# Attention with experts: ten of sixteen chunks are normalised inside attention, and the residual is scattered in expert order

### Which function is being tuned?

```python
xn = layernorm(x)                                        # [32, 256, 128]
allowed = (col <= row) & (row - col < 32)
attn = softmax(where(allowed, q @ k.T / sqrt(8), -inf))  # q, k, v = xn @ W.T + b
attention = (attn @ v) @ Wo.T + bo

logits = xn @ w_router.T                                 # 16 experts, the best one of them
inputs_e = sigmoid(logits_e) * mask_e * xn
expert = (up * silu(gate)) @ down_proj[e]                # gate, up = split(inputs_e @ gate_up_proj[e])
shared = silu(xn @ w_gate.T) * (xn @ w_up.T) @ w_down.T
out = x + attention + shared + expert
```

### What does the change do?

Only chunks 0 to 5 are normalised, turned and routed before attention. Chunks 6 to 15 are done one for each of batches 0 to 9: statistics and normalisation on VectorE, four transposes and four router matmuls on TensorE through the shared PSUM banks, the copies and the store on ScalarE. The routing moves to batches 10 to 13, and all of GpSimd's scatters and the loads of the experts' weights to pairs 7 and later. The rows to be scattered are loaded from x again. The residual is no longer stored to `out`: 64 further indirect DMAs from GpSimd scatter it to `rest_keep` in expert order (beforehand filled with zeros by 10 stores). The expert stage loads a tile of it beside each tile of rows, VectorE adds the expert's result to it, and a plain indirect DMA writes `out` in place of the accumulating one. The expert stage waits for all the experts' weights and, before its first residual load, for all the residual scatters.

```diff
--- before.py
+++ after.py
@@ -58,8 +58,9 @@
...
+FIRST_CHUNKS = 6
+PREP_AT, LOGIT_AT = 4, 9
+EARLY_X = 10
...
-ROUTE_AT = [(0, 1), (0, 3), (0, 5), (0, 7), (0, 11), (0, 13), (1, 4), (1, 6), (1, 7), (1, 8), (1, 13),
-            (2, 1), (2, 3), (2, 7), (2, 11), (2, 13), (3, 4), (3, 7), (3, 12), (3, 15)]
-RANK_AT = (0, 15)
+ROUTE_AT = [(10, 1), (10, 3), (10, 5), (10, 7), (10, 11), (10, 13), (11, 4), (11, 6), (11, 7), (11, 8), (11, 13),
+            (12, 1), (12, 3), (12, 7), (12, 11), (12, 13), (13, 4), (13, 7), (13, 12), (13, 15)]
+RANK_AT = (10, 15)
+SCATTERS_FROM = 7
...
+    if FIRST_CHUNKS + n < PAIRS and j in (PREP_AT, LOGIT_AT):
+        uses.append(("prep" if j == PREP_AT else "logit", FIRST_CHUNKS + n, 0))
...
+        rest_dram = nc.dram_tensor("rest_keep", [SORTED * P, D], F32).ap()
...
-            def store_rest(i, step):
-
-                step.wait(sp, bo_added, i + 1)
-                sp.dma_start(out_by_chunk[i], x_res[:, i * PT:i * PT + PT, :]).then_inc(out_stored, 16)
-
+            for n in range(2):
+                sp.wait_ge(stacks_masked, n + 1)
+                stack_parts(n, plain)
             for i in (0, 1):
-                sp.wait_ge(xnT_stored[i], 16)
                 load_xnT(i, plain)
-            sp.wait_ge(stacks_masked, 2)
-            stack_parts(0, plain)
-            stack_parts(1, plain)
+            for c in range(EARLY_X, PAIRS):
+                load_x(c)
+            stack_max(0, plain)
             sp.wait_ge(stacks_masked, SLOTS)
             stack_parts(2, plain)
-            stack_max(0, plain)
-            for b in range(2):
-                sp.wait_ge(xnT_stored[b], 16 * (PAIRS // 2))
             stack_max(1, plain)
...
-                if i >= 1:
-                    store_rest(i - 1, step)
...
             by_tile = sorted_dram.rearrange("(s p) c -> s p c", p=P)
+            rest_by_tile = rest_dram.rearrange("(s p) c -> s p c", p=P)
 
             def load_row(s):
...
-            over_sorted(load_row)
...
+            def load_rest(s):
+                sp.dma_start(rest_ring[:, s % RING, :], rest_by_tile[s]).then_inc(rest_loaded[s % RING], 16)
+
+            for s in range(RING):
+                load_row(s)
+            sp.wait_ge(second_out, ITEMS * BATCHES)
+            for b in range(2):
+                sp.wait_ge(rest_sent[b], 16 * TILES // 2)
+            for s in range(RING):
+                load_rest(s)
+            for s in range(RING, SORTED):
+                load_row(s)
+                load_rest(s)
+
+
+            for s in range(SORTED - RING, SORTED):
+                sp.wait_ge(y_sent[s % RING], 16 * (s // RING + 1))
...
-            for g in range(2):
-                nc.gpsimd.tensor_copy(send[:, g, :, 0:D], x_res[:, g * PT:g * PT + PT, :]).then_inc(send_made, 1)
+            make_rstd(FIRST_CHUNKS)
...
-                    pool.wait_ge(send_made, 2)
-                if g >= 2:
-                    pool.wait_ge(sent[b], 16 * PT * (g // 2))
+                    load_send(0)
+                if g + 1 < PAIRS:
+                    load_send(g + 1)
+                pool.wait_ge(send_loaded[b], 16 * (g // 2 + 1))
                 for k in range(PT):
                     t = g * PT + k
-                    nc.gpsimd.tensor_scalar(send[:, b, k, 0:D], x_res[:, t, :] if g >= 2 else send[:, b, k, 0:D],
+                    nc.gpsimd.tensor_scalar(send[:, b, k, 0:D], send[:, b, k, 0:D],
...
+            def scatter_rest(i):
+
+                pool.wait_ge(bo_added, i + 1)
+                if i == 0:
+                    pool.wait_ge(rest_blanked, 16 * (SORTED // 8))
+                for t in range(i * PT, i * PT + PT):
+                    nc.gpsimd.indirect_dma_start(
+                        rest_dram, bass.IndirectOffsetOnAxis(slot[:, t:t + 1].bitcast(U32), 0),
+                        x_res[:, t, :], None, bounds_check=SORTED * P - 1, oob_is_err=False).then_inc(rest_sent[i % 2], 16)
...
-            next_expert = 0
+            next_scatter = next_rest = next_expert = 0
             for i in range(PAIRS):
-                if i >= 2:
-                    scatter(i)
                 if i >= 1:
                     add_bo(i - 1)
-                if i == 1:
-                    scatter(0)
-                    scatter(1)
-                while next_expert < min(EXPERTS, 2 * (i - 1)):
+                for c in (FIRST_CHUNKS + 2 * i + 1, FIRST_CHUNKS + 2 * i + 2):
+                    if c < PAIRS:
+                        make_rstd(c)
+                while next_scatter < min(PAIRS, 2 * (i - SCATTERS_FROM + 1)):
+                    scatter(next_scatter)
+                    next_scatter += 1
+                while i >= SCATTERS_FROM and next_rest < min(i, 3 * (i - SCATTERS_FROM + 1)):
+                    scatter_rest(next_rest)
+                    next_rest += 1
+                if i == SCATTERS_FROM:
+
+                    for b in range(2):
+                        pool.wait_ge(xnT_stored[b], 16 * (PAIRS // 2))
+                while next_expert < min(EXPERTS, 2 * (i - SCATTERS_FROM + 1)):
                     load_expert(next_expert)
                     next_expert += 1
             add_bo(PAIRS - 1)
-            pool.wait_ge(bo_added, PAIRS)
-            pool.dma_start(out_by_chunk[PAIRS - 1], x_res[:, TILES - PT:TILES, :]).then_inc(last_stored, 16)
-            pool.wait_ge(out_stored, 16 * (PAIRS - 1))
-            pool.wait_ge(last_stored, 16)
+            scatter_rest(PAIRS - 1)
 
             def send_back(s):
                 pool.wait_ge(y_done, s + 1)
                 nc.gpsimd.indirect_dma_start(
                     out, bass.IndirectOffsetOnAxis(ring[:, s % RING, D:D + 1].bitcast(U32), 0),
-                    e_y[:, s % 8, :], None, bounds_check=TOKENS - 1, oob_is_err=False,
-                    compute_op=ALU.add).then_inc(y_sent[s % 8], 16)
+                    rest_ring[:, s % RING, :], None, bounds_check=TOKENS - 1, oob_is_err=False).then_inc(y_sent[s % RING], 16)
...
-            act.dma_start(wr_sb[:, :], wr).then_inc(const_loaded, 16)
+            for dst, src in ((wq_sb[:, :], wq), (bq_sb[:, :], bq), (wk_sb[:, :], wk), (bk_sb[:, :], bk)):
+                act.dma_start(dst, src).then_inc(qk_loaded, 16)
...
+            def take_prep(c):
+                b = shared_wait_out(act, [("prep", c, 0), ("logit", c - 2, 0)], plain)
+                act.wait_ge(logits_out, min(c - 1, FIRST_CHUNKS))
+                act.wait_ge(xnT_stored[c % 2], c // 2 * 16)
+                act.activation(chunkT[c % 2], shared_bank[b][:, :], ACT.Copy).then_inc(shared_used[b], 1)
+
+            def store_prep(c):
+                shared_wait_used(act, [("prep", c, 0)], plain)
+                act.dma_start(xnT_dram[c], chunkT[c % 2]).then_inc(xnT_stored[c % 2], 16)
+
+            def take_late_logits(c):
+                b = shared_wait_out(act, [("logit", c, 0)], plain)
+                act.activation(logits[:, c * PT:c * PT + PT, :], shared_bank[b][:, 0:PT * E].rearrange("p (t e) -> p t e", e=E),
...
+                    if FIRST_CHUNKS + n < PAIRS:
+                        if j == PREP_AT:
+                            take_prep(FIRST_CHUNKS + n)
+                        if j == PREP_AT + 1:
+                            store_prep(FIRST_CHUNKS + n)
+                        if j == LOGIT_AT:
+                            take_late_logits(FIRST_CHUNKS + n)
...
+                    if 2 <= n < 4 and j % 3 == 0 and (6 * (n - 2) + j // 3) < SORTED // 8:
+
+                        part = 6 * (n - 2) + j // 3
+                        act.dma_start(rest_dram[part * 8 * P:(part + 1) * 8 * P, :].rearrange("(p r) c -> p r c", p=P),
+                                      blank[:, 0:D].unsqueeze(1).to_broadcast([P, 8, D])).then_inc(rest_blanked, 16)
...
+            def turn_late(c):
+                b = shared_open(pe, ("prep", c, 0), plain)
+                pe.wait_ge(xn_by_vector, c - FIRST_CHUNKS + 1)
+                for k in range(PT):
+                    last = nc.tensor.transpose(shared_bank[b][:, k * P:(k + 1) * P], xn[c % 2][:, k, :], ident)
+                last.then_inc(shared_out[b], 1)
...
+            def route_late(c):
+                b = shared_open(pe, ("logit", c, 0), plain, after=[("prep", c, 0)])
+                for k in range(PT):
+                    last = nc.tensor.matmul(shared_bank[b][:, k * E:(k + 1) * E], chunkT[c % 2][:, k * P:(k + 1) * P],
+                                            wr_sb[:, :], start=True, stop=True)
...
-            for c in range(PAIRS):
-                turn_chunk(c)
-                if c >= 1:
-                    route_chunk(c - 1)
-                if c == 1:
-                    pe.wait_ge(weights_loaded, 16 * 12)
-                    pe.wait_ge(prepared, 1)
-                if c in (1, 2):
-                    for what in "qk":
-                        project_first(what, c - 1)
-                if c in (FIRST_AT, SECOND_AT):
-                    n = (FIRST_AT, SECOND_AT).index(c)
```

(227 more changed lines are left out.)

5 lines of the change are left out of this document (1 added, 4 removed).

### What does the profiler show before the change?

How to read it: one execution, slowest core, us unless ns; L and a number is a source line. 1 busy time by engine, 2 the same in 40 slices (tenths; PEclk the granted TensorE clock), 3 DMA queues, 4 the chain that set the end, 5 groups by cost and what they waited for, 6 DMA issues and landing times.

```text
span 703.2 us, 23325 instructions
## 1 busy us (share of the span) xinstructions
PE 611.5 (87%) x9044; PEld 400.4 (57%) x9044; DVE 395.0 (56%) x1000; ACT 387.2 (55%) x1042; POOL 310.5 (44%) x351
## 2 busy tenths in 40 slices
PE   3667879899969999999999999999998999999960
PEld 2456635566645567556565665665654666665540
DVE  4763377886453655546646655655522666666540
ACT  4665245556545565665656656656664555555530
POOL 4645000107852351632615403404300688888885
PEclk9755589999989999999999999999999999999995
DMA  9554079344655456555455363363302355545430
GB/s 266 163 134 119 34 186 219 77 94 90 150 132 113 93 111 128 121 120 111 107 110 128 83 116 80 78 126 80 76 23 63 57 75 69 73 65 73 66 35 0
DMA packets 113452, 71.06 MB, mean 101 GB/s; under 512 B 9728, under 2 KB 106624, under 8 KB 113344
## 3 DMA queue, kind: packets, MB, share of 16 engines
q1 hardware_dynamic: 82512, 43.69, 29.5%
q0 software_dynamic: 15696, 15.10, 12.4%
q10 hardware_dynamic: 15136, 10.78, 5.8%
HBM read 21.26 MB, written 23.36 MB: 63 GB/s over the span
## 4 chain that ended last, share of the span: by engine, by line
PE 49%; DMA 10%; issue 7%; POOL 5%; DVE 3%; SPq 3%; ACT 2%; POOLq 0%; DVEq 0%; ACTq 0%
PE bank L776 9%; PE bank L755 8%; PE bank L728 7%; PE bank L922 6%; DMA out<-stack 5%; DMA stack<-parts 5%; PE bank L742 4%; PE bank L911 3%; PE bank L806 3%; POOL out L516 2%; SPq L371 2%; PE bank L803 2%; PE bank L904 2%; PE bank L721 1%; POOL sorted_keep L478 1%
## 5 line engine op out<-in xcount | busy, mean ns | idle before, releaser
L606 ACT ACTIVATE probs<-bank 128x320 f32<-128x320 f32 (+1 forms) x512 | 194.9, 412 | 131.4 <-PE bank L755 123.5
L755 PE MATMUL bank<-stack 123*128 123x160 bf16 (+1 forms) x1024 | 134.1, 230 | 15.7 <-ACT probs L606 13.7
L486 POOL TENSOR_TENSOR x_res<-x_res,bo_sb 128x512 f32<-128x512 f32 x16 | 21.2, 1327 | 282.7 <-DVE x_res L1110 282.7
L755 PEld LDWEIGHTS bank<-stack 123*128 123x128 bf16 x1024 | 76.0, 98 | 112.0 <-issue 53.8
L516 POOL DMA_INDIRECT out<-stack x80 | 124.4, 1555 | 26.9 <-issue 17.1
L1079 DVE TENSOR_REDUCE neg_max<-bank 128x8 f32<-128x512 f32 x128 | 87.6, 688 | 71.1 <-PE bank L742 70.2
L776 PE MATMUL bank<-probs,v_sb 128*18 128x160 f32 (+1 forms) x2048 | 114.2, 295 | 0.1
L922 PE MATMUL bank<-gu_sb,stack 128*128 x160 | 82.2, 596 | 0.3 <-ACT stack L661 0.3
L478 POOL DMA_INDIRECT sorted_keep<-send,slot x64 | 67.7, 1058 | 27.5 <-issue 14.6
L742 PE MATMUL bank<-stack 120*32 120x64 bf16 x4096 | 62.2, 197 | 2.9 <-issue 1.4
L742 PEld LDWEIGHTS bank<-stack 120*32 120x32 bf16 x4096 | 58.0, 98 | 7.1 <-issue 1.9
(11 more groups left out here) (131 smaller groups left out, 993.4 us busy)
## 6 DMA issues: line engine op xcount, KB each, us to landing
stack<-parts SPq DMA_DIRECT2D x180, 128.0 KB
sorted_keep<-blank ACTq DMA_DIRECT2D x10, 528.0 KB, 7.7
stack<-sorted_keep SPq DMA_DIRECT2D x80, 66.0 KB, 2.0
x_res<-in_x SPq DMA_DIRECT2D x16, 256.0 KB, 4.8
xnT_keep<-dn_sb ACTq DMA_DIRECT2D x16, 256.0 KB, 3.9
xnT<-xnT_keep SPq DMA_DIRECT2D x16, 256.0 KB, 2.6
gu_sb<-in_wgu POOLq DMA_DIRECT2D x16, 256.0 KB, 3.3
out<-x_res SPq DMA_DIRECT2D x15, 256.0 KB, 7.1
```

Source lines behind the costliest of these rows:

```text
L606: act.activation(probs[:, j % 4, :, 0:width], second_bank[j % 2][:, :].rearrange("p (u w) -> p u w", u=2)[:, :, 0:width], ACT.Exp).then_in ...
L755: last = nc.tensor.matmul(second_bank[j % 2][:, u * 256:u * 256 + width], stack[n % SLOTS][0:ROWS_K, h, 1, k0:k0 + P], stack[n % SLOTS][0: ...
```

### How long did it take before?

| what | value |
|---|---|
| time, median of 3 runs | 706.63 us (703.09 to 707.53) |
| profiled execution: its own time, and its span | 705.01 us, 703.2 us |
| busy: TensorE, VectorE, ScalarE, GpSimd | 611.5, 395.0, 387.2, 310.5 us |
| first second-score matmul of batch 0 (L755) | 88.47 us |
| first gate and up matmul of the expert stage (L922) | 541.91 us |
| TensorE busy in 200 to 300 us, in 400 to 500 us | 93.55 us, 96.54 us |
| granted TensorE clock in 40 to 80, 80 to 110, 400 to 500 us | 0.50, 0.73, 1.00 of full |
| GpSimd waiting for `x_res` before L486, in 110 to 540 us | 266.2 us |
| TensorE busy in 580 to 620, in 660 to 703 us | 40.00 us, 20.16 us |

### What happened to the run time?

Slower: a run takes 2.0% more time than it did.

The changed kernel takes 720.35 us (median of 4 runs, 717.86 to 723.54), against 706.52 us before: a ratio of 1.0204, with a 95% interval of 1.0152 to 1.0256. So it is slower by some 2% (1.5 to 2.6%).

A forecast was written before the change was run, and what follows sets the result against it. Limits: waits at a low granted clock until 88.5 us, TensorE in attention, TensorE then GpSimd in the expert stage. 560 + 3 + 127 + 6 = 696 us, plus a few for the clock: 698 us, range 674 to 715.

The forecast's parts named there:

- Attention starts near 54 us: Prologue: with ten chunks moved out of it, attention was to start near 54 us, 34 us less.
- The ten chunks add 20 us to attention, which ends near 527 us: Attention: transposes, router matmuls and waits on shared banks were to add 20 us; end near 527 us instead of 541.9.
- TensorE becomes the limit of the expert stage, at 1.64 us per tile: Expert stage: with plain scatters TensorE was to set the pace, 80 x 1.64 = 131 us plus some 6 us of tail.
- The stage ends 133 us after the residual can be loaded (127 of tiles, 6 of tail): Expert stage: after 3 us for loads, 127 us of tiles and 6 us of tail were to follow.
- GpSimd's work takes 280 us, from 280 to 560 us: Transition: scatters (190 us), scaling, weight loads, additions and row loads were to take 280 us, ending 33 us after attention.
- the sum (696 us): Whole kernel: GpSimd's end at 560 us, plus 3 for loads, 127 of tiles and 6 of tail, 696 us.
- the strongest way to the other side: Transition: GpSimd's backlog is 50 us rather than 33 and the clock restarts low, so the expert stage ends at 718 us.

### Why was the prediction wrong?

The main cause of the 2% loss: the change gives GpSimd 128 scatters, the scaling and the weights to do in the last nine of sixteen pairs, and then makes the whole expert stage wait until it is through. It was through 48 us after attention (575.3 against 527.6 us), so the stage's first result came at 578.5 us instead of 547.1 us before the change. That is 31.4 us lost, and the stage itself, 14.3 us shorter from its first result to the end, gave back less than half of it. With the waits for landed scatters taken out of GpSimd's queue by a third buffer for the rows that it scales and scatters, all its work kept, the kernel took 687.99 us in place of 720.35 us. With the residual scatters left out (a single run, its output without the residual) it took 671.45 us. Each half of the change gains alone: ten chunks inside attention with the old accumulating end took 685.42 us, and the scattered residual with the old prologue and early routing 697.97 us, against 706.65 us for the kernel before in the same runs. Together they lose, since one half makes GpSimd start late and the other gives it more to do and puts it on the path. Nor do the gains add up once the waits are gone: with the third buffer the two halves together (687.99 us) were no faster than the ten moved chunks alone (685.42 us).

- *Attention starts near 54 us.* It did, at 53.5 us.
- *The ten chunks add 20 us to attention, which ends near 527 us.* The end was right, at 527.2 us, and the length grew by 21.2 us. But the chunks are only part of it, so it is partly luck that the term came out right: with the ten chunks moved and the old end kept, attention grew by 12.9 us (465.4 for 452.5). The other 8 us came with the rest of the change, and their cause stays open. With the third buffer, where GpSimd's transfers come closer together, attention took 482.1 us. There, in 280 to 519 us, first-score matmuls waited 4.2 us for the loads of the stacks, and the granted clock was 0.96; with the ten chunks moved alone they waited 0.2 us in all, and the clock was 0.99. Denser transfers may delay these loads, but these are single profiles, and no run separates that from the clock.
- *TensorE becomes the limit of the expert stage, at 1.64 us per tile.* Right: ten tiles took 16.45 us.
- *The stage ends 133 us after the residual can be loaded (127 of tiles, 6 of tail).* It took 141.8 us from the first result. The tiles were right, 126.1 us from the first result to the last tile's gate matmul (704.6 us); the tail was mis-sized, with 15.7 us from there to the end in place of 6. Of these, 8.8 us come after the last plain scatter has been issued; after the last accumulating one in the kernel before it was 5.7 us. The restart after the stall, at a mean granted clock of 0.86 from 576 to 600 us, cost little: the 74 tiles from 581 to 705 us were some 2 us longer than at 1.64 us each.
- *GpSimd's work takes 280 us, from 280 to 560 us.* **This is the step that failed, and it is a term that was left out.** It started at 282.3 us and took 293 us. The work that the prediction priced came to some 267 us (176 for the 128 scatters with the gaps before them, 43 for scaling and marking rows, 22 for the weights, 13 for asking for rows, 13 for the additions), so it was even priced some 13 us too high, which hid about half of what was missing. What it left out were the waits in GpSimd's own queue: the load of the next rows waits for the buffer, and the buffer for its scatters to land, 1.6 to 6.1 us at each of seven places and 28.2 us in all. The code showed the wait: two buffers are used in turn, two groups are done in each pair, and in the second of them the next load is asked for right behind the scatters out of the buffer that it refills. The kernel before did one group in a pair and scaled from `x_res` in SBUF, and its scaling waited 0.3 us in all. The Trainium skill, in "DMA: Bandwidth & Descriptors", section "Anatomy of one DMA — SWDGE (gpsimd) path", says that the fixed cost of such a DMA is mostly the time until its write is confirmed, above all in HBM, and not its setup. By that a wait for landing in this queue costs microseconds each time, and the trace agrees, with 1.6 to 6.1 us.

So of the 24 us by which the sum (696 us) missed the span (720.3 us) 15 lie in GpSimd's chain (it started 2 us late and took 13 us longer), and 9 in the tail of the stage. The prediction had named this very outcome as the strongest way to the other side (a backlog of 50 us, 718 us), and gave slower a chance of 0.22. Its own sum already had GpSimd 33 us behind attention, so every microsecond left out of that queue was bound to come out in the time; the range should have leaned to the slow side.

### What carries over to other kernels?

When a change gates a stage on an engine that was off the path, add up that engine's whole queue in the new window, the waits in program order included: a buffer that is refilled right after its scatters costs their landing each time, 28 us here at seven places. Two changes that each gain can lose together when one delays an engine's start and the other loads it; look for what they share, and time them apart. And it is the slack that decides, not the idle time: with the ten chunks moved and the old end kept, the same waits were 40.1 us, and GpSimd still had 16.7 us to spare before attention's last sum.

### What did the runs show of the hardware?

- An indirect DMA of 128 rows costs GpSimd about 1 us if it is plain (in the changed kernel 64 of them 64.5 us, 64 others 63.6 us, and 80 onto `out` 77.7 us; in the kernel before 64 of them 67.7 us) and 1.55 us if it accumulates, plus 0.30 us between two of them. In the expert stage of the kernel before the accumulating ones went out 1.86 us apart (80 of them, at 549.0 to 695.9 us); with the plain ones TensorE's 1.64 us per tile set the pace.
- After the last plain scatter had been issued, the kernels took 8.2 to 8.8 us to their end (four kernels), and after the last accumulating one 5.6 and 5.7 us (two kernels). Why the plain ones took longer wasn't looked into. The last scatter of the changed kernel, whose span is 720.3 us, and of the kernel before, whose span is 703.2 us:

```profile
710.53 0.97 POOL L548 DMA_INDIRECT out<-stack  x1 [0.30 <-issue]
695.90 1.55 POOL L516 DMA_INDIRECT out<-stack  x1 [0.30 <-issue]
```

- The same scaling of rows took GpSimd 574 ns each in the changed kernel, 478 ns with the third buffer and 629 ns with the ten chunks moved alone, where nothing of it was changed. No run explains it.
